# Attention with the reciprocal sums written by ScalarE to three quadrants, in place of a matmul that spreads them

**Trace summary.** The page is one execution under the profiler, slowest core; times in us unless marked ns, Lnnn a source line. Parts: engine busy times, 40 slices in busy tenths (PEclk is TensorE's granted clock), DMA queues, the critical chain, the costliest instruction groups (busy, mean ns, idle before and its releaser), DMA issues. The chain is left out here.

```text
span 6996.1 us, 113305 instructions
## 1 busy us (share of the span) xinstructions
PE 6308.6 (90%) x32336; PEld 2528.0 (36%) x32336; DVE 4756.5 (68%) x6624; ACT 3504.2 (50%) x4086; POOL 4504.1 (64%) x2185
## 2 busy tenths in 40 slices
PE   8999997888899999788889999978889999997887
PEld 2222222656222222265622222226553222222655
DVE  6777772775777777277577777727757777763765
ACT  4555554433555555443355555544335555564343
POOL 2888883655288888365528888836552888883655
PEclk8999998998899999899889999989988999998998
DMA  0000000000000000000000000000000000000000
GB/s 27 0 0 0 0 0 1 1 0 1 25 0 0 0 0 0 1 1 0 1 25 0 0 0 0 0 1 1 0 1 25 0 0 0 0 0 1 1 0 12
DMA packets 7125, 21.94 MB, mean 3 GB/s; under 512 B 2592, under 2 KB 2720, under 8 KB 6816
## 3 DMA queue, kind: packets, MB, share of 16 engines
q1 hardware_dynamic: 6944, 19.62, 0.8%
HBM read 10.96 MB, written 8.39 MB: 3 GB/s over the span
## 5 line engine op out<-in xcount | busy, mean ns | idle before, releaser
L1019 DVE TENSOR_REDUCE arena<-ps 128x1 f32<-128x512 f32 x4096 | 2656.4, 688 | 822.6 <-PE ps L396 794.6
L804 ACT ACTIVATE arena<-ps 128x1024 f32<-128x1024 f32 x2048 | 2044.9, 1024 | 1275.3 <-PE ps L406 1269.3
L1248 POOL TENSOR_TENSOR arena<-arena 128x1024 f32<-128x1024 f32 x640 | 1507.6, 2356 | 563.5 <-PE ps L424 354.9
L1252 POOL TENSOR_TENSOR arena<-arena 128x1024 f32<-128x1024 f32 x640 | 1508.9, 2358 | 98.0 <-ACT arena L804 57.2
L396 PE MATMUL ps<-arena 96*128 (+1 forms) x4096 | 1495.0, 396 | 30.4 <-DVE arena L1019 25.5
L421 PE MATMUL ps<-arena 128*32 128x512 f32 x8192 | 1492.7, 607 | 21.4 <-POOL arena L1252 20.4
L424 PE MATMUL ps<-arena,cst 128*32 128x512 f32 x2816 | 1475.0, 607 | 0.0
L406 PE MATMUL ps<-arena 98*128 (+1 forms) x4096 | 1218.7, 384 | 124.4 <-ACT arena L804 124.4
L1292 POOL TENSOR_TENSOR arena<-arena 128x1024 f32<-128x1024 f32 x448 | 845.6, 1914 | 570.0 <-DVE ps L1142 554.2
L396 PEld LDWEIGHTS ps<-arena 96*128 (+1 forms) x4096 | 396.4, 97 | 1550.6 <-DVE arena L1019 989.6
L897 ACT ACTIVATE ps<-ps 128x1024 f32<-128x1024 f32 x448 | 431.2, 1006 | 1015.8 <-PE ps L602 1015.8
(11 more groups left out here) (113 smaller groups left out, 5107.3 us busy)
## 6 DMA issues: line engine op xcount, KB each, us to landing
x<-x_in SPq DMA_DIRECT2D x16, 512.0 KB, 7.7
out<-arena SPq DMA_DIRECT2D x16, 512.0 KB, 6.9
arena<-arena SPq DMA_DIRECT2D x256, 1.0 KB
cst<-consts_in SPq DMA_DIRECT2D x1, 2320.5 KB, 9.0
arena<-raw_in SPq DMA_DIRECT2D x1, 192.0 KB, 9.0
```

Of the source, the lines that this page charges most:

```text
L804: nc.scalar.activation(p32[:, u % NB, :], src, ACT.Exp, scale=SCALE).then_inc(s_p32, 1)
L1019: nc.vector.tensor_reduce(mx[:, m:m + 1], ps[:, bank, :], AX.X, ALU.max).then_inc(s_red, 1)
L1248: nc.gpsimd.tensor_tensor(acc[:, g % 2, :], p32[:, u % NB, :], p32[:, (u + 1) % NB, :], ALU.add).then_inc(s_pair, 1)
L1252: nc.gpsimd.tensor_tensor(acc[:, g % 2, :], acc[:, g % 2, :], p32[:, (u + 2) % NB, :], ALU.add).then_inc(s_acc, 1)
```

**Old kernel.**

| | us |
|---|---|
| time, median of 3 | 6997.55 |
| profiled execution, its own time | 6997.88 |
| its span in the profile | 6996.1 |
| PE (TensorE matmul) busy | 6308.6 (90%) |
| DVE (VectorE) busy | 4756.5 (68%) |
| POOL (GpSimd) busy | 4504.1 (64%) |
| ACT (ScalarE) busy | 3504.2 (50%) |

**Reference program.**

```python
x_ln = layernorm(jnp.transpose(x, (0, 2, 3, 1)), ln1_w, ln1_b)
qkv = jnp.einsum('bhwc,oc->bohw', x_ln, qkv_w)
...
scores = jnp.einsum('bhdn,bhdm->bhnm', q, k) * scale
attn = jax.nn.softmax(scores, axis=-1)
out = jnp.einsum('bhnm,bhdm->bhdn', attn, v)
...
out = jnp.einsum('bchw,oc->bohw', out, proj_w) + proj_b[None, :, None, None]
x = x + out
```

**Change tried.** The spread matmul goes, with its constant and its place in the ring. ScalarE writes the reciprocals three times, each time from partitions 96 to 127 to another quadrant of a new tile rcps, behind steps 4, 5 and 6; the logarithm moves from behind step 4 to behind step 3. VectorE multiplies by that tile. A second "none" stands behind "turn", so the ring keeps its 36 places a chunk, and VectorE raises s_red by 3 when it has read the turned maxima, where it was 2.

```diff
@@ -48,7 +48,7 @@
 TILES = 4 * NCH
 GROUPS_J = 6
 ROUNDS = 11
-READ_SUMS = (1, 4, 6)
+READ_SUMS = (1, 3, 4, 5, 6)
 EPS = 1e-5
 QS = 16.0
 SCALE = 1.0 / (QS * QS * float(np.sqrt(HD)))
@@ -71,7 +71,7 @@
 
 def ring_order():
 
-    behind = {1: ["turn", "none"], 8: ["spread"], 11: ["project"]}
+    behind = {1: ["turn", "none", "none"], 11: ["project"]}
     return [what for u in range(UNITS) for what in
             [m for m in step_order(u) if not isinstance(m, str)] + behind.get(u, [])]
 
@@ -84,7 +84,7 @@
 
 def ring_real(first, has_next, has_max):
 
-    there = {"turn": has_next, "none": has_next, "spread": not first, "project": not first}
+    there = {"turn": has_next, "none": has_next, "project": not first}
     return [there[what] if isinstance(what, str) else has_max for what in RING]
 
 
@@ -158,11 +158,12 @@
         at_p = used[0]
         p32 = take([NB, 1024])
         acc = take([2, 1024])
-        osb, lns, rcp = take([TC]), take([TC]), take([TC])
+        osb, lns = take([TC]), take([TC])
         onrm = take([TC])[0:96, :]
         mx, cneg = take([TILES]), take([4])
         chi, clo = take([128], F16)[0:4, :], take([128], F16)[0:4, :]
         pcur = take([128])[0:96, :]
+        rcps = take([TC])[0:96, :]
 
         used[0] = at_p
         xc, sq, rstd, z, xln = (take([2, TC]) for _ in range(5))
@@ -432,12 +433,6 @@
                     pe.wait_ge(s_red, free)
                     nc.tensor.transpose(ps[0:4, bank, 0:128], cneg[:, :], w("ident")).then_inc(s_ct, 1)
 
-                def spread_sums(J, bank, free):
-                    pe.wait_ge(s_rcp, J + 1)
-                    pe.wait_ge(s_red, free)
-                    nc.tensor.matmul(ps[0:96, bank, :], w("spread")[96:128, 0:96], rcp[96:128, :],
-                                     start=True, stop=True).then_inc(s_bc, 1)
-
                 def out_project(J, bank, free):
                     pe.wait_ge(s_on, START + J + 1)
                     pe.wait_ge(s_pcur, J + 1)
@@ -472,14 +467,11 @@
                                 max_tile(j + 2, what, head_base(j + 2), *in_ring(b, j, what, real))
                         if u == 1 and has_next:
                             turn_max(J + 1, *in_ring(b, j, "turn", real))
-                        if u == 8 and not first:
-                            spread_sums(J - 1, *in_ring(b, j, "spread", real))
                         if u == 11 and not first:
                             out_project(J - 1, *in_ring(b, j, "project", real))
                 heads(pe, attend)
                 tail = b * RING_IMAGE + RING_FIRST + NJ * len(RING)
-                spread_sums(b * NJ + NJ - 1, RB3[0], tail + 1)
-                out_project(b * NJ + NJ - 1, RB3[1], tail + 2)
+                out_project(b * NJ + NJ - 1, RB3[0], tail + 1)
 
 
                 pe.wait_ge(s_red, RING_START + (b + 1) * RING_IMAGE)
@@ -812,9 +804,12 @@
                     elif u == 2:
                         act.wait_ge(s_oev, START + J + 1)
                         nc.scalar.activation(lns[96:128, :], osb[96:128, :], ACT.Ln).then_inc(s_lns, 1)
-                    elif u == 3:
-                        act.wait_ge(s_lns, J + 1)
-                        nc.scalar.activation(rcp[96:128, :], lns[96:128, :], ACT.Exp, scale=-1.0).then_inc(s_rcp, 1)
+                    else:
+                        n = u - 3
+                        if n == 0:
+                            act.wait_ge(s_lns, J + 1)
+                            act.wait_ge(s_on, START + J)
+                        nc.scalar.activation(rcps[32 * n:32 * n + 32, :], lns[96:128, :], ACT.Exp, scale=-1.0).then_inc(s_rcp, 1)
 
                 def copy_sums(J):
                     act.wait_ge(s_pv, GROUPS_J + (J + 1) * GROUPS_J)
@@ -822,7 +817,7 @@
                     nc.scalar.activation(osb[:, :], ps[:, OB, :], ACT.Copy).then_inc(s_oev, 1)
                 nc.scalar.preload_act_table_set("natural_log_exp_and_others")
                 qchunks(act, attend)
-                for u in range(1, 4):
+                for u in range(1, 6):
                     read_sums(b * NJ + NJ - 1, u)
 
                 L2 = L0 + NCH
@@ -1035,14 +1030,11 @@
                     nc.vector.scalar_tensor_tensor(out=clo[:, :], in0=turned, scalar=1.0 / ROW, in1=chi[:, :],
                                                    op0=ALU.mult, op1=ALU.subtract).then_inc(s_clo, 1)
                     dve.wait_ge(s_clo, J + 1)
-                    dve.sem_inc(s_red, 2)
-
-                def scale_sums(J, bank):
-                    dve.wait_ge(s_bc, J + 1)
-                    nc.vector.tensor_tensor(onrm[:, :], osb[0:96, :], ps[0:96, bank, :],
-                                            ALU.mult).then_inc(s_on, 1)
-                    dve.wait_ge(s_on, START + J + 1)
-                    dve.sem_inc(s_red, 1)
+                    dve.sem_inc(s_red, 2 if first else 3)
+
+                def scale_sums(J):
+                    dve.wait_ge(s_rcp, 3 * (J + 1))
+                    nc.vector.tensor_tensor(onrm[:, :], osb[0:96, :], rcps[:, :], ALU.mult).then_inc(s_on, 1)
 
                 def add_heads(j, J, bank):
                     dve.wait_ge(s_proj, START + J + 1)
@@ -1078,16 +1070,16 @@
                         if u == 1 and has_next:
                             max_rows(J + 1, bank("turn"))
                         if u == 8 and not first:
-                            scale_sums(J - 1, bank("spread"))
+                            scale_sums(J - 1)
                         if u == 11 and not first:
                             add_heads(j - 1, J - 1, bank("project"))
                     if first or not has_max:
                         not_used(j, real)
                 qchunks(dve, attend)
-                scale_sums(b * NJ + NJ - 1, RB3[0])
-                add_heads(NJ - 1, b * NJ + NJ - 1, RB3[1])
-                dve.wait_ge(s_red, RING_START + (b + 1) * RING_IMAGE - 1)
-                dve.sem_inc(s_red, 1)
+                scale_sums(b * NJ + NJ - 1)
+                add_heads(NJ - 1, b * NJ + NJ - 1, RB3[0])
+                dve.wait_ge(s_red, RING_START + (b + 1) * RING_IMAGE - 2)
+                dve.sem_inc(s_red, 2)
 
                 L2 = L0 + NCH
                 centre(0, 0, L2)
```

More of the change, by code:

```diff
@@ L110 @@
         "conv_b", "gn_w", "gn_b", "conv1d_b", "dt_b"]
-WIDTHS = {"mean": 128, "ident": 128, "ones": 32, "wq": 384, "wk": 384, "wv": 128, "proj": 512, "spread": 128, "head_bias": 4,
+WIDTHS = {"mean": 128, "ident": 128, "ones": 32, "wq": 384, "wk": 384, "wv": 128, "proj": 512, "head_bias": 4,
           "w1": 256, "w2": 256, "vecs": len(VECS), "conv": 9 * 128, "xi": 256, "z": 256, "dt": 128, "bc": 128,
@@ L210, in build @@
         s_st, s_p32, s_pair, s_acc, s_pv, s_oev = sems("st p32 pair acc pv oev")
-        s_lns, s_rcp, s_bc, s_on, s_pcur, s_proj = sems("lns rcp bc on pcur proj")
+        s_lns, s_rcp, s_on, s_pcur, s_proj = sems("lns rcp on pcur proj")
         s_fc1, s_gelu, s_fc2, s_x2 = sems("fc1 gelu fc2 x2")
@@ L1370, in layout @@
     parts["proj"] = np.concatenate([np.broadcast_to(pw, (3, HD, 512)).reshape(96, 512), np.zeros((32, 512), np.float32)])
-    parts["spread"] = np.full((128, 128), 1.0 / 32, np.float32)
     parts["head_bias"] = np.stack([L0("proj_b")] + [np.zeros(C, np.float32)] * (HEADS - 1), 1)
```

**Estimate beforehand.** TensorE was taken to set the attention's pace, busy 384.77 of 400 us. 128 us gained less 73 us of waiting gave 55 us off, 6943 us, stated as 6945; range 6915 to 6982.

**After the run.** Run time went up by 1.4%.

The changed kernel takes 7097.08 us (median of 4 runs, 7095.83 to 7104.48) against 6997.91 us before (6991.65 to 7000.90): a ratio of 1.0145, 95% interval 1.0128 to 1.0163, so about 99 us slower. The profiled execution's span is 7094.0 us, at a mean granted clock of 0.921 where it was 0.938.

The account below looks back on a forecast made before the run.

Parts of the forecast that it names:

- the tile's wait: At the turn: the first maximum tile waits until VectorE has read the turned maxima, starting about 0.6 us later.
- the logarithm's: At the turn: the logarithm (0.63 us), one step earlier, delays the third exponential, and the scores wait the same 0.6 us.
- 120 x 0.61 = 73 us: TensorE's loss at the turn: two overlapping waits counted as one, in 30 chunks with maximum tiles in each image.
- VectorE's multiplication stays: VectorE's multiplication remains when the spread matmul goes; no cost was counted for it.
- The gain: TensorE's queue without the spread matmul: 124 x 1.03 = 128 us off; nothing counted at each image's end.
- The wait at the turn: Waits of maximum tile and scores behind the turn overlap and count as one: 120 x 0.61 = 73 us added.
- The strongest way to the other side: Both waits at the turn add up, exponentials stay late through steps 5 to 7: 1.3 us a chunk, 7026 us.

**Why the prediction was wrong.**

The prediction said 6945 us, with 1.03 us a chunk gained and one wait of 0.61 us lost. Measured: 7097.08 us against 6997.91 before, outside its range, and slower. A chunk is the work of one head on 512 queries, about 30 us long; "the turn" is the transposition of the row maxima, early in it. There are 120 full chunks from turn to turn.

**The main cause of the loss is TensorE's clock.** The second empty place behind the turned maxima, and the logarithm one step earlier, each ask for a wait of 0.5 to 0.7 us in TensorE's queue right behind the turn, 1 to 2 us after another idle time of 0.9 us that was there before. In the changed kernel the granted clock then falls to 0.5 (1.2 GHz) for 3.4 or 6.8 us, in 45 of 120 chunks, and in three more it rises late from the stage ahead; this costs 82 of the 99 us. With that wait alone put into the kernel before, spread matmul and all, 35 of 120 chunks fell and the kernel took 7148.20 us. With both sources of the wait taken out of the changed kernel none fell, and it took 6957.47 us, 140 us less than the change as it stands. Taking out one alone left the falls: 32 chunks (7094.39 us) with the tile's wait away, 33 (7030.92 us) with the logarithm's. Those 7030.92 us and the 6957.47 have the same chunk of 29.60 us at full clock, so the 73 us between them are the falls alone. The prediction priced the wait at its own length ("120 x 0.61 = 73 us") and left out what it does to the speed of the matmuls behind it. That is the first step that failed: the two waits cost 140 us in place of 73, of which 82 are the clock and 54 (120 x 0.45) their length. Without the falls the changed kernel would take about 7015 us, by my estimate (7097.08 less 82), near the time before and still 70 us above the forecast; most of that is the next step.

**"VectorE's multiplication stays" was the second wrong step.** Before, one operand of it lay in PSUM and it took 0.68 us, whatever ran beside it. Now both lie in SBUF. In the changed kernel, for all 124 executions that start while a GpSimd addition runs, it ends 0.55 us after that addition, at 1.26 us in the median; the four that start with GpSimd idle take 0.69 us. With both waits away it takes 1.51 us. The GpSimd addition behind it takes 2.69 us in place of 2.36. VectorE's maxima come late by the longer multiplication, and with them their banks and TensorE. With an operation of the same size and one SBUF operand, a chunk went from 29.60 to 28.93 us and the kernel from 6957.47 to 6878.05 us. So the price is 0.67 us a chunk, 79 us in all, where the prediction put nothing. The Trainium skill, on its page "SBUF — State Buffer", section "SBUF: two separate sides", says that a VectorE operation with two SBUF inputs and a GpSimd operation that reads SBUF exclude each other on a pair of ports for the whole instruction; the traces agree, with these numbers.

**The gain was right.** The forecast of 1.03 us a chunk for the spread matmul is met: 29.97 to 28.93 us in the kernel with both waits away and one SBUF operand, where nothing else is added. In the kernel's time that is 120 us (6997.91 to 6878.05) of the 128 forecast.

**The three parts make up the whole**: 120 us gained, 79 lost to the multiplication, 140 to the waits, 99 us slower. The forecast had 128, nothing and 73. The split holds to some 6 us, by which the kernel before itself differed between the occasions on which these kernels were timed (6991.81 to 6997.91).

**The wait at the turn was right in its place and nearly in its size, but at full clock it acts by another way.** The forecast was one overlapped wait of 0.61 us. The tile does wait 0.72 us in place of 0.17, and waits of tile and scores do overlap (30.05 us a chunk with and without the tile's). Put alone into the kernel before, the wait costs its full length, 0.56 us: 29.97 to 30.53. In the changed kernel a chunk without a fall is longer by 0.45 us for the logarithm, by none for the tile. There the stretch behind the turn ends with the multiplication, which hangs on GpSimd's additions; it ends 14.6 us behind the turn with the logarithm early and 14.1 with it later, with or without the tile's wait. What moved it in these runs is the late exponential, for which GpSimd's first addition waits 0.36 us.

**The sum at full clock** is -1.04 + 0.67 + 0.45 = +0.08 us a chunk, 30.05 against 29.97: what the matmul gives is spent already before the clock falls.

**The strongest way to the other side was named as two waits that add up**, 1.3 us a chunk and 7026 us. They don't add up. The loss came from somewhere else, and it was larger.

**What to carry to other kernels.**

Where TensorE runs near its full time at full clock, a new wait can cost more than its own length, here 140 us in place of 73: look whether it falls beside an idle time that is already there, and take the granted clock before and after as part of the sum. When an operand of a VectorE operation moves from PSUM to SBUF, look at what GpSimd does at that time; here the operation waited for the end of a whole GpSimd addition, and it was the finish of that one, not the operation's own length, that set the time. Moving work between engines also moves the exponentials, additions and bank places around it, so each of these is to be checked for who waits next: here two small edits, the place of an empty slot and a logarithm one step later, turn 1.45% of loss into 0.55% of gain.

**What I had not expected of the hardware.**

- With one idle time of 0.95 us a chunk, and one of 0.17, none of the 120 chunks before shows a fall; with the second one at 0.5 to 0.7 us within 2 us of the first, some chunks fell and others with the same two waits did not (45, 35, 32 and 33 of 120 fell in four kernels). What picks the chunk I have not shown.
- A fall costs 1.0 to 1.6 us in a chunk where it lasts 3.4 us, and 2.5 to 3.1 where it lasts 6.8; the four kernels lost 70 to 82 us to them and to the late rises, whatever their chunks' length.
- A multiplication with two SBUF operands took between 0.69 and 1.80 us in the changed kernel, and up to 2.88 with both waits away; the eight of over 2.8 us started within 0.11 us of the start of an addition and ended 0.55 us after it. One with an operand in PSUM took 682 to 685 ns in 128 executions.
